# Two layer loops merged into one phase each: local attention with its feed forward, and the retention network

### What is the reference?

```python
# L1_ffn: six layers, then silu; 16 heads of 64, windows of 32 keys that look one window back
for n in range(6):
    x = x + attn_layer(shift_tokens(x), Wqkv, qs, ksc, Wo)      # l2norm, rotary, local softmax, Wo
    xn = layernorm(shift_tokens(x)) * g + bln
    a, gate = split(xn @ W1 + b1)                               # 341 each
    x = x + (a * gelu(gate)) @ W2 + b2
# shift_tokens: the upper half of the features comes from the token before
# L3_attn: four layers
def block(h, p):
    k, q, v = split(h @ wkqv)
    r = tril(q @ k.T / sqrt(d)) / row_norm                      # row_norm = 1 + sqrt(row)
    r = (r / clip(abs(r.sum(-1)), 1.0)) @ v
    a, gate = split(r @ w1 + b1)
    m = groupnorm1(a * silu(gate) @ w2 + b2)                    # over (sequence, feature) of a batch
    y = m + h
    f = gelu(y @ wf1 + bf1) @ wf2 + bf2
    return layernorm(f + y)
```

### What was edited?

The local layer becomes one phase. Its weights are loaded in two parts: those of the feed forward at the start of the layer's own phase, and those of the next layer's attention behind the last output product. Shift, norm and feed forward go by batch; those of the first batches stand in the queues within the last rounds of the attention, and subtracting the mean is a product with a constant matrix (identity minus 1/128). The last step of a batch also fills its strip for the next layer.

```diff
-            def _(sp):
-                sp.dma_start(W, ins["F1"][bass.ds(layer, 1)].rearrange("l p n -> (l p) n")).then_inc(layer_loaded, 16)
-
...
-        shift_tokens(nc, hB, m.slab(12))
-        layer_norm(nc, m, m.slab(12), m.slab(13), w("ln_g"), w("ln_b"), tag="f1")
-        gated_feed_forward(nc, m, w, m.slab(13), hB, hA)
+    with nc.Fori(0, F1_LAYERS) as layer:
+        local_layer(nc, m, ins, layer, w, for_attention, for_forward, angles, tables, shifted, qBD, hA, hB)
 
...
-def windowed_attention(nc, m, w, tables, shifted, qBD, hA, hB):
+def local_layer(nc, m, ins, layer, w, for_attention, for_forward, angles, tables, shifted, qBD, hA, hB):
...
+            sp.dma_start(for_forward, ins["F1F"][bass.ds(layer, 1)].rearrange("l p n -> (l p) n")).then_inc(forward_loaded, 16)
             for u in range(UNITS):
...
+            sp.wait_ge(forward_loaded, 16)
+            sp.wait_ge(out_product, UNITS // 2)
+            sp.dma_start(for_attention, ins["F1A"][bass.ds(layer, 1)].rearrange("l p n -> (l p) n")).then_inc(next_loaded, 16)
+            sp.wait_ge(next_loaded, 16)
 
...
+            def centre(b):
+                pe.wait_ge(shift_done, 2 * b + 2)
+                if b < 2:
+                    pe.wait_ge(unit_normed, UNITS)
+                elif b == 2:
+                    pe.wait_ge(cen_copied, 1)
+                else:
+                    pe.wait_ge(pT_copied, 2 * UNITS)
+                nc.tensor.matmul(ps[:, (0, 1, 0, OWN)[b], :], m.centre, moved_on[b], start=True, stop=True).then_inc(centred, 1)
+
+            def variance(b):
+                pe.wait_ge(centre_squared, b + 1)
...
+                for t in range(4):
+                    last = nc.tensor.matmul(ps[:, 3 if b == 3 else MIX, 4 * b + t:4 * b + t + 1], sq[b][:, t * P:t * P + P], m.mean[:, 0:1],
+                                            start=True, stop=True)
...
+            def spread(b):
+                pe.wait_ge(variance_root, 2 if b == 3 else 1)
...
+                for t in range(4):
+                    root_column = stats[:, 48 + 4 * b + t:49 + 4 * b + t].broadcast_to([P, P])
+                    last = nc.tensor.matmul(ps[:, OWN if b == 3 else MIX, t * P:t * P + P], root_column, m.ident, start=True, stop=True)
+                last.then_inc(spread_ready, 1)
+
...
+            def up(n):
+                b, c = chunks[n]
+                pe.wait_ge(biased, b + 1)
...
+                elif n == 1:
+                    pe.wait_ge(masked_step, MAX_STEPS * (UNITS - 1) + 1)
+                else:
+                    pe.wait_ge(hidden_ready, n - 1)
+                rows = FF1_ROWS[c]
+                nc.tensor.matmul(ps[0:rows, PAIR[n % 2][1], :], w("up", (3 + c) * P, rows), x[b], start=True, stop=True)
+                nc.tensor.matmul(ps[0:rows, PAIR[n % 2][0], :], w("up", c * P, rows), x[b], start=True, stop=True).then_inc(up_product, 1)
+
...
+            def down(b):
+                pe.wait_ge(hidden_ready, 3 * b + 3)
...
+                    pe.wait_ge(down_added, b)
+                for c in range(3):
+                    rows = FF1_ROWS[c]
+                    last = nc.tensor.matmul(ps[:, MIX, :], w("down", c * P, P, rows), hidden[b % 2][c][0:rows, :], start=(c == 0), stop=(c == 2))
+                last.then_inc(down_product, 1)
+            for i in range(UNITS + 6):
...
+                if i == UNITS:
+                    centre(0)
+                    centre(1)
+                if i == UNITS + 1:
+                    centre(2)
+                    variance(0)
+                    variance(1)
+                    variance(2)
+                if i == UNITS + 2:
+                    spread(0)
+                    up(0)
+                if i == UNITS + 3:
+                    spread(1)
+                    up(1)
+                if i == UNITS + 4:
+                    up(2)
+                if i == UNITS + 5:
+                    up(3)
+            spread(2)
+            up(4)
+            down(0)
+            up(5)
+            centre(3)
+            up(6)
+            variance(3)
+            up(7)
+            spread(3)
+            up(8)
+            down(1)
+            up(9)
+            down(2)
+            up(10)
+            up(11)
+            down(3)
 
...
+            def square_centred(b):
+                act.wait_ge(centred, b + 1)
+                bank = (0, 1, 0, OWN)[b]
+                nc.scalar.activation(sq[b], ps[:, bank, :], ACT.Square).then_inc(centre_squared, 1)
+                nc.scalar.activation(cen[b], ps[:, bank, :], ACT.Copy).then_inc(cen_copied, 1)
...
+            def gelu(n):
+                rows = FF1_ROWS[chunks[n][1]]
+                act.wait_ge(up_product, n + 1)
...
+                if i == UNITS:
+                    square_centred(0)
+                    square_centred(1)
+                if i == UNITS + 1:
+                    square_centred(2)
+                if i == UNITS + 2:
+                    bias(0)
+                    nc.scalar.preload_act_table_set("gelu_and_others")
+                if i == UNITS + 3:
+                    gelu(0)
+                    bias(1)
+                if i == UNITS + 4:
+                    gelu(1)
+            for n in range(2, len(chunks)):
+                gelu(n)
+                if n == 3:
+                    bias(2)
+                if n == 5:
+                    square_centred(3)
+                if n == 7:
+                    bias(3)
 
...
+            def shift(b):
+                dve.wait_ge(resid_done, 4 * b + 4)
+                for rows, start in ((slice(0, 64), 1), (slice(64, P), 0)):
+                    nc.vector.tensor_copy(moved_on[b][rows, :], hB[rows, b, start:start + SEQ]).then_inc(shift_done, 1)
...
+            def finish(b):
+                dve.wait_ge(down_product, b + 1)
+                nc.vector.scalar_tensor_tensor(out=hA[:, b, 1:PADSEQ], in0=ps[:, MIX, :], scalar=w("b_down"),
+                                               in1=hB[:, b, 1:PADSEQ], op0=ALU.add, op1=ALU.add).then_inc(down_added, 1)
+                dve.wait_ge(down_added, b + 1)
+                for rows, start in ((slice(0, 64), 1), (slice(64, P), 0)):
+                    nc.vector.tensor_copy(shifted[rows, b, REACH:STRIP], hA[rows, b, start:start + SEQ])
...
+                if i == UNITS:
+                    shift(0)
+                    shift(1)
+                if i == UNITS + 1:
+                    shift(2)
+                if i == UNITS + 2:
+                    variance_roots(0, 12)
+                    scale(0)
+                if i == UNITS + 3:
+                    gated(0)
+                    scale(1)
+                if i == UNITS + 4:
+                    gated(1)
+            shift(3)
+            gated(2)
+            gated(3)
+            scale(2)
+            gated(4)
+            gated(5)
+            finish(0)
+            gated(6)
+            variance_roots(12, 4)
+            gated(7)
+            scale(3)
+            gated(8)
+            finish(1)
+            gated(9)
+            finish(2)
+            gated(10)
+            gated(11)
+            dve.wait_ge(next_loaded, 16)
+            by_side = w("scales").rearrange("p (o n) -> p o n", o=1).broadcast_to([P, 4, 4 * HD1])
+            nc.vector.tensor_tensor(tables.rearrange("p t k d -> p t (k d)"), angles.rearrange("p t k d -> p t (k d)"), by_side, ALU.mult)
+            finish(3)
 
```

```diff
+        @block.tensor
+        def _(pe):
+            def derive(layer):
...
+            def project(u):
+                layer, b = place(u)
+                if layer:
+                    pe.wait_ge(h_ready, u - BATCH + 1)
+                if u >= 1:
+                    pe.wait_ge(r_ready, u)
+                src = given(u)
+                nc.tensor.matmul(ps[:, 0, :], derived[:, layer, 0:P], src, start=True, stop=True).then_inc(p_product, 1)
+                for t in range(4):
+                    last = nc.tensor.matmul(ps[:, 1, t * P:t * P + P], src[:, t * P:t * P + P], w(u, "v"), start=True, stop=True)
+                last.then_inc(v_product, 1)
...
+            def gate(u):
+                pe.wait_ge(r_ready, u + 1)
...
+                nc.tensor.matmul(ps[:, 5, :], w(u, "m1", P, P), r, start=True, stop=True).then_inc(m1_product, 1)
+                nc.tensor.matmul(ps[:, 6, :], w(u, "m1", 0, P), r, start=True, stop=True).then_inc(m1_product, 1)
+
+            def score(u):
+                pe.wait_ge(p_copied, u + 1)
+                src, q = given(u), p[u % 2]
+                for c in range(4):
+                    last = nc.tensor.matmul(ps[:, 2, c * P:c * P + P], src[:, c * P:c * P + P], q[:, c * P:c * P + P], start=True, stop=True)
...
+                    pe.wait_ge(scaled_ready, u - 2)
+                nc.tensor.matmul(ps[:, 3, 0:384], src[:, 0:P], q[:, P:512], start=True, stop=True)
+                nc.tensor.matmul(ps[:, 3, 384:512], src[:, 2 * P:3 * P], q[:, 3 * P:512], start=True, stop=True).then_inc(side_product, 1)
```

(215 more changed lines are left out.)

415 lines of the change are left out of this document (220 added, 195 removed).

### What does the profiler show before the change?

The page is one execution under the profiler, slowest core; times in us unless marked ns, Lnnn a source line. Parts: engine busy times, 40 slices in busy tenths (PEclk is TensorE's granted clock), DMA queues, the critical chain, the costliest instruction groups (busy, mean ns, idle before and its releaser), DMA issues. The chain is left out here.

```text
span 5521.9 us, 77266 instructions
## 1 busy us (share of the span) xinstructions
PE 4022.7 (73%) x25236; PEld 2563.8 (46%) x25236; DVE 3786.7 (69%) x7355; ACT 2632.8 (48%) x6895; POOL 2173.7 (39%) x1599
## 2 busy tenths in 40 slices
PE   4399698698698798798868759666666665876666
PEld 2166366366366466466343433333333333544443
DVE  5698498497597597597263653799999998322323
ACT  2188388388387487486222211333333333353433
POOL 0276276276275375374121200366666665000000
PEclk7699799899899899899677779655555555677777
DMA  0011011011011011111000000000000000000000
GB/s 16 28 43 42 29 40 43 30 41 43 29 42 40 32 42 37 35 42 35 10 1 9 1 23 0 1 1 1 1 1 1 1 1 1 7 13 5 5 5 8
DMA packets 47608, 108.18 MB, mean 20 GB/s; under 512 B 8832, under 2 KB 8960, under 8 KB 45696
## 3 DMA queue, kind: packets, MB, share of 16 engines
q1 hardware_dynamic: 47232, 103.41, 6.2%
HBM read 29.98 MB, written 1.05 MB: 6 GB/s over the span
## 5 line engine op out<-in xcount | busy, mean ns | idle before, releaser
L873 POOL TENSOR_TENSOR slabs<-slabs 128x512 f32<-128x512 f32 x768 | 975.9, 1299 | 522.8 <-DVE slabs L807 522.8
L1639 DVE MAX8 slabs<-slabs 128x8 f32<-128x512 f32 x1084 | 691.6, 679 | 58.0 <-ACT slabs L1576 58.0
L606 PE MATMUL psum<-slabs 128*128 128x512 f32 x768 | 407.8, 657 | 272.1 <-DVE slabs L807 160.1
L1665 POOL TENSOR_SCALAR slabs<-slabs 128x512 f32<-128x512 f32 x256 | 399.7, 1561 | 471.6 <-DVE slabs L1645 471.6
L749 ACT ACTIVATE slabs<-slabs 128x96 f32<-128x96 f32 x1536 | 551.7, 360 | 42.6 <-PE psum L650 42.4
L1560 ACT ACTIVATE slabs<-slabs 128x512 f32<-128x512 f32 x316 | 211.8, 720 | 728.2 <-DVE slabs L1645 728.2
L862 POOL TENSOR_TENSOR slabs<-slabs 128x768 f32<-128x768 f32 x192 | 344.9, 1796 | 535.3 <-DVE slabs L784 534.7
L1498 PE MATMUL psum<-constants,slabs 128*128 128x128 f32 x1264 | 301.9, 402 | 301.0 <-POOL slabs L1668 300.0
L1641 DVE MATCH_REPLACE8 slabs<-slabs 128x512 f32<-128x512 f32 x768 | 513.0, 675 | 0.0
L1489 PE MATMUL psum<-slabs 8*128 8x512 f32 (+1 forms) x632 | 346.6, 1089 | 164.3 <-ACT slabs L1576 164.2
L642 PEld LDWEIGHTS psum<-weights,slabs 128*128 128x128 f32 x3072 | 372.2, 192 | 100.6 <-issue 86.1
(11 more groups left out here) (358 smaller groups left out, 8508.3 us busy)
## 6 DMA issues: line engine op xcount, KB each, us to landing
slabs<-slabs SPq DMA_DIRECT2D x192, 192.0 KB, 2.5
slabs<-slabs SPq DMA_DIRECT2D x192, 128.0 KB, 2.5
slabs<-F SPq DMA_DIRECT2D x6, 2756.5 KB, 10.3
slabs<-slabs SPq DMA_DIRECT2D x144, 64.0 KB, 2.1
weights<-S SPq DMA_DIRECT2D x4, 645.0 KB, 3.8
weights<-M SPq DMA_DIRECT2D x1, 2184.0 KB, 9.1
weights<-R SPq DMA_DIRECT2D x2, 1079.5 KB, 5.1
slabs<-x SPq DMA_DIRECT2D x1, 1024.0 KB, 4.9
```

The source lines that it names most:

```text
L606: last = nc.tensor.matmul(ps[:, i, :], tokens, w(name, 512 * half, 512), start=True, stop=True)
L873: nc.gpsimd.tensor_tensor(out[:, at, :], normed[:, at, :], table, ALU.mult).then_inc(rope_done, 1)
L1639: nc.vector.max(eight, work[side] if k else scores[slot + side]).then_inc(picked[b], 1)
L1665: nc.gpsimd.tensor_scalar(kept[n % 2], scores[slot], tops[:, slot, TOPK - 1:TOPK], None, ALU.is_ge).then_inc(kept_ready, 1)
```

### How long did it take before?

| what | value |
|---|---|
| time, median of 3 runs | 5544.11 us (5533.84 to 5544.77) |
| the profiled execution's own time | 5523.66 us |
| its span | 5521.9 us |
| TensorE busy, granted clock over the span | 4022.7 us (73%), 0.792 |
| VectorE, ScalarE, GpSimd busy | 3786.7, 2632.8, 2173.7 us |
| a local layer, load to load | 406.8 us, six of them from 218 us on |
| a retention layer, load to load | 140.4 us, four of them from 4948 us on |

### Faster or slower?

Run time went down by 6.0%.

The new kernel takes 5207.34 us (median of 4 runs, 5204.31 to 5209.42) against 5544.44 us for the kernel before, measured beside it: a ratio of 0.9396, 95% interval 0.9384 to 0.9408, or 337 us less.

What follows compares the result with a forecast made beforehand. The prediction took chains of short phases to bound the kernel where the change acts; 190 us from the local layers and 150 us from retention, 340 us off 5544, gave 5205 us, range 5130 to 5290.

Steps and rivals of the forecast that it cites:

- 190 us from the local layers: Local layers: about 34 us saved in each of five layers and 20 us in the layer whose load stays exposed.
- 150 us from retention: Retention phase: 415 us forecast against 563, through units at different stages filling each other's waits.
- A round is 22 us of TensorE: Retention round: about 13 whole matmuls at 0.86 us, 16 of 128 columns at 0.40, 16 of one column at 0.27.
- the price of a 128-column product: Retention round: each of 16 products of 128 columns was taken to cost 0.40 us of TensorE.
- Sixteen rounds are 350 us, the rest 65: Retention: sixteen rounds 350 us; three or four partial rounds, loads and derived weights some 65 us; 415 us in all.
- Nearly every wait has other products in front of it: Retention rounds: the four stages are of different units, so other products stand before nearly every wait.
- 35 us behind the last output product in place of 77.8: Local layer's tail: 16 up and 12 down products, one batch's norm, some 5 us for last sum, strip and border.
- the fourth pair of up products: Local layer: four of the twelve pairs of up products were to run under the drain of the attention.
- the border: End of a local layer: some 5 us for the last sum, the strip and the phase border.
- 8 us a layer given back in the drain: Attention's drain in a local layer: the added work there delays the attention, costing 8 us a layer.
- the set-up and the last layer together: Local layers outside the five: the forecast had 20 us saved in the layer whose load stays exposed.

### Why the time was forecast right and its two halves wrong

The forecast was 5205 us; measured were 5207.34. It rested on 190 us from the local layers and 150 us from retention. With the new retention alone put into the old kernel, that kernel took 5346.9 us instead of 5539.5: retention gives 193 us, and the new kernel's further 140 us are the local layers'. So retention gave 43 us more than forecast and the local layers 50 us less. That the sum fits is luck.

The main cause of the measured outcome is overlap of independent units on TensorE's in-order queue. In retention TensorE was busy for 369.0 of 563.1 us at a granted clock of 0.78; now it is busy for 326.8 of 381.8 us at 0.92: of the 181 us between them, 139 are idle time and 42 busy time. In the local layers the same is done on a smaller scale: the norm and the first up products of the feed forward stand between the last products of the attention, which is worth about 12 of the 24.8 us that a layer saved. With retention's same instructions taken unit by unit (a unit is one batch in one layer) the kernel took 5483.98 us: a unit needs 39.15 us instead of 20.43, the whole gain of retention is lost and 84 us more.

Point by point:

- **"A round is 22 us of TensorE."** A round is one step of retention's pipeline, with four units in it, one in each stage. Mis-sized: it is 18.70 us, plus 1.73 us idle. The step that failed is the price of a 128-column product, 0.40 us. It came from the old norm's spread (the root of each token copied to all partitions by products), sixteen products in 6.3 us, a stretch in which the granted clock was 0.58:

```profile
582.00:588.30 6.30, 6.30 (x33) 6.14 (x32) 4.16 (x15) 1.47 (x3) 0.00 (x0) 0.58 0.00 0
```

```profile
5009.95:5010.85 0.90, 0.90 (x10) 0.89 (x9) 0.00 (x0) 0.61 (x2) 0.00 (x0) 1.00 0.00 0
```

  The first fence is the kernel before (columns: window, length, busy time of matmuls, weight loads, VectorE, ScalarE, GpSimd, then the clock), the second the same kind of product in a dense round of the new one: four in 0.90 us, 0.23 each. Sixteen of them are 3.6 us and not 6.4. The one-column products cost 0.22 instead of 0.27 (ten in 2.16 us), the 0.86 us of a whole product held, since that price had been taken at clock 1.00. The Trainium skill (TensorE: Matmul & The Clock Gate, section "Wait — 56ns, not 53.3ns?") puts back-to-back matmuls N / 1.2 GHz apart at the low clock and N / 2.4 GHz plus 2.5 ns at the full one. Four such steps of 512 columns would be 1.71 us and 0.86 us (an estimate by that page); the traces agree, with a whole float32 product behind another at 1.71 us where the granted clock was 0.50 (4863.76 to 4865.47 us in the new kernel) and at 0.86 us where it was 1.00.
- **"Sixteen rounds are 350 us, the rest 65."** Measured: 327 us from the first round's projection (4829.8) to the end of the sixteenth (5157.0), and 55 us for the rounds behind it, the loads and the derived weights. The sixteen are not alike: the first two, not yet full, take 12.3 and 18.1 us, the next two 22.0 and 22.1, nine 20.4, and the last three 23.4, 23.4 and 22.0; in the first of these three the granted clock was 0.86, and 0.53 in its first 6.5 us. That sixteen rounds of 20.43 us come to the same 327 is chance. Retention was forecast at 415 us and took 381.8.
- **"Nearly every wait has other products in front of it."** Right. One wait is left in a full round, 1.73 us for the product that makes r, behind the group gain in VectorE's queue. With that product moved ahead of the group gain the round shortened by only 0.28 us: 0.85 us became waits for the gain and the root, and the same products are recorded busy for 0.5 us more. The kernel took 13 us less, but only 8.4 of that are in retention, and the full rounds' 0.28 us explain 3 of these; the rest is in the first rounds, where more of the wait went, and in how many rounds ran at a lower clock.
- **"35 us behind the last output product in place of 77.8."** This is the tail of a local layer, from the attention's last product to the next layer's first. Half missed, and here the local half went wrong. The tail was 75.6 us and not 77.8: the window I used ran past the next layer's first projection. The new tail is 41.6 us. Of that the products take 32.6 us (569.0 to 601.6), forecast at 30; the 2.8 us more are two waits, 1.20 for the last batch's root and 1.56 for the last gated chunk. (Within the 30 us two errors cancel: the fourth pair of up products ran behind the attention and not under it, 1.7 us, and the norm's products took 3.6 us and not 6.) Then come 9.0 us to the next projection, forecast at 5. This term, the border, was the worst: 7.3 us from the last strip copy on. With 32 unused semaphores added to the phase it grew by 1.83 us, so the phase's 48 semaphores account for about 48 x 0.057 = 2.7 us, an estimate. Before, the jump back and the start of the queues could run beside the exposed load of 10 us; that hiding the load brought them onto the path is argued from the two timelines.
- **"8 us a layer given back in the drain."** Right: the attention takes 343.1 us from first projection to last product, 8.8 more than the 334.3 of before. With nothing in the drain, the steps moved behind the attention, the attention is 11.4 us shorter and the tail 21.9 longer; that kernel took 68 us more, so the fill is the largest part of the local gain. With the attention weights' load issued late instead, the kernel took 35 us more: the idle time before the next projection grew from 9.1 to 15.7 us.

So a layer saved 24.8 us from load to load (24.2 from first projection to first projection) and not 34. Five of them are 121 us and not 170; the set-up and the last layer together gave the other 20.7 us, forecast at 20. Retention saved 185 to 193 us and not 150, and the two misses add up to almost nothing. That the total came out 2 us off says nothing for the parts.

### What carries over to other kernels?

Take the price of an operation from a stretch that has the clock of the stretch it will move to; the old norm's products ran at a granted clock of 0.58, and the same product in a dense round cost little more than half. When a load or another wait is hidden, look at what ran in its shadow (clearing of semaphores, the jump of the loop, the first instructions of each queue), since that is the next thing on the path. Long serial work on small statistics costs little when other units' products stand between its steps; merging phases without interleaving units can be slower than the phases were. Before a few microseconds between two kernels are explained, compare repeats of the same round or layer within each trace: here they differ by 3 and by 5 us.

### What did the runs show of the hardware?

- A phase end costs a share for each of its semaphores: 32 more took 1.83 us more, 0.057 us each, and about as much at each of five borders.
- The same round of products took 20.43 or 23.4 us, behind the same wait of 1.73 us: in the long one the granted clock was 0.53 for the first 6.5 us, and 0.86 over the round, in the usual one 0.98 to 1.00. The number of such rounds in retention was one to three in five traces of the same code.
- After the jump back to the start of a loop whose body is one long phase, 3.3 us passed between the first DMA issue and TensorE's first product, with the wait put down to "issue". In the first layer, entered without a jump, TensorE started at 225.90 us, ahead of the DMA issue at 226.01.
- A float32 product of 128x512 took 0.86 us at full clock, the time of four passes of 512 columns at 2.4 GHz (4 x 512 / 2.4 = 853 ns), which agrees with the four passes that the Trainium skill (FP8 and Floating Point Precision, section "TensorE Precision Notes") gives for true FP32.
- A one-column float32 product took 0.22 us at full clock, as much as one of 128 columns (0.23): the ten that make the row sums cost 2.16 us of each round.
